# A third decay buffer, an earlier place for a read-back, and a spread of exponentials in a perceiver block's state-space stage

## The edit

The decay gets a third buffer. It lies over tiles that are dead by then (`shared` holds biases, top values and small tiles of layer 0) and is cleared by GpSimd at p = 64. Decays of half 2 and later are made half an iteration earlier, and wait for the scan three halves back. On VectorE the step size's sum (`add_log`) moves from turn 3 to turn 6 of its iteration, behind the odd half. In the queue the read-back of the first four halves (`load_wide(i, 0)`) is issued straight behind the store, ahead of the B/C load of that slot. Context attention's exponentials, two in each of four slots, become one in each of eight.

```diff
+DECAYS_HELD = 3
...
+        shared = sb("shared", [P, 4 * S])
-        decay = [cut(arena, start, 4, S) for start in (3072, 15360)]
+        decay = [cut(arena, start, 4, S) for start in (3072, 15360)] + [cut(shared, 0, 4, S)]
...
-        top = sb("top", [P, T, TOPK // 8, 8])
+        top = cut(shared, 512, T, TOPK // 8, 8)
...
                         for i in passes(-2, p):
                             store_wide(i)
+                            load_wide(i, 0)
                     if slot == 0:
-                        for i in passes(-1, p):
-                            load_wide(i, 0)
                         for i in passes(0, p):
                             load_wide(i, 1)
...
+                if p == SSM_P[0]:
+                    pool.memset(decay[DECAYS_HELD - 1], 0.0).then_inc(ssm_zeroed, 1)
...
-            def ctx_exp(b, m):
-                if m == 0:
+            def ctx_exp(b, t, m):
+                if m == 0 and t == 0:
                     act.wait_ge(c_nmax, b + 1)
-                for t in range(T):
-                    part = sc[:, t, m * 1024:(m + 1) * 1024]
-                    act.activation(part, part, ACT.Exp, scale=1.0 / 16.0, bias=cmax[:, t:t + 1], accum_out=cden[:, t, m:m + 1]).then_inc(c_exp, 1)
+                part = sc[:, t, m * 1024:(m + 1) * 1024]
+                act.activation(part, part, ACT.Exp, scale=1.0 / 16.0, bias=cmax[:, t:t + 1], accum_out=cden[:, t, m:m + 1]).then_inc(c_exp, 1)
...
-                if n >= 2:
-                    act.wait_ge(scanned, n - 1)
+                if n == DECAYS_HELD - 1:
+                    act.wait_ge(ssm_zeroed, DECAYS_HELD + 1)
+                if n >= DECAYS_HELD:
+                    act.wait_ge(scanned, n - DECAYS_HELD + 1)
...
-                        if 0 <= n < CTX_CHUNKS // 2:
-                            ctx_exp(b, n)
+                        if 0 <= n < CTX_CHUNKS // 2 * T:
+                            ctx_exp(b, n % T, n // T)
...
                         for i, half in halves(0, p, 1):
-                            decays(i, half)
+                            if half == 1:
+                                decays(i, half)
+                        for i, half in halves(-1, p, 0):
+                            if half:
+                                decays(i, half)
...
-                        for i, half in halves(-1, p, 0):
-                            if half:
+                        for i, half in halves(-1, p, 1):
+                            if half > 1:
                                 decays(i, half)
...
                 if turn == 3:
-                    for i in passes(-2, p):
-                        add_log(i)
...
                 if turn == 6:
+                    for i in passes(-2, p):
+                        add_log(i)
```

More of the change, by code:

```diff
@@ L242, in attention @@
         accT = cut(early, 0, GROUPS, S)
-        recip = sb("recip", [P, T, H])
-        chk = sb("chk", [P, T * H])
+        recip = cut(shared, 704, T, H)
+        chk = cut(shared, 736, T * H)
         least = sb("least", [P, 1])
@@ L268, in attention @@
         bk = sb("bk", [P, GROUPS])
-        bv = sb("bv", [P, E])
-        bo = sb("bo", [P, E])
+        bv = cut(shared, 0, E)
+        bo = cut(shared, E, E)
         xn = cut(early, 2560, T, E)
@@ L327, in attention @@
         gK = Vbd
-        gV = sb("gV", [P, HG, D])
+        gV = cut(shared, 640, HG, D)
         gv = sb("gv", [P, HG * VP + 32 - VP])
@@ L335, in attention @@
         gacc = Mpad.rearrange("p c s -> p (c s)")
-        gturn = sb("gturn", [P, T, HG, 32])
+        gturn = cut(shared, 768, T, HG, 32)
         gone = sb("gone", [P, T, HG])
@@ L1310, in _ @@
                 if p == CTX_SLOT[0] // CROSS_PER + 3:
-                    for i in range(2):
+                    for i in range(DECAYS_HELD - 1):
                         pool.memset(decay[i], 0.0).then_inc(ssm_zeroed, 1)
@@ L1501, in decays @@
                 if n == 0:
-                    act.wait_ge(ssm_zeroed, 3)
+                    act.wait_ge(ssm_zeroed, DECAYS_HELD)
                     act.wait_ge(a_ready, 1)
-                if n >= 2:
-                    act.wait_ge(scanned, n - 1)
+                if n == DECAYS_HELD - 1:
+                    act.wait_ge(ssm_zeroed, DECAYS_HELD + 1)
+                if n >= DECAYS_HELD:
+                    act.wait_ge(scanned, n - DECAYS_HELD + 1)
                 for j in range(4):
-                    ins = act.activation(decay[n % 2][:, j, 1:S], dt4[k][:, j, 1:S], ACT.Exp, scale=A[:, d, 4 * k + j, q:q + 1])
+                    ins = act.activation(decay[n % DECAYS_HELD][:, j, 1:S], dt4[k][:, j, 1:S], ACT.Exp, scale=A[:, d, 4 * k + j, q:q + 1])
                 ins.then_inc(decay_ready, 1)
@@ L1791, in half_states @@
                 dve.wait_ge(decay_ready, n + 1)
-                dve.tensor_tensor_scan(flat(states), flat(decay[n % 2]), inputs, 0.0, ALU.mult, ALU.add).then_inc(scanned, 1)
+                dve.tensor_tensor_scan(flat(states), flat(decay[n % DECAYS_HELD]), inputs, 0.0, ALU.mult, ALU.add).then_inc(scanned, 1)
                 if not driven:
```

## The computation

```python
# context attention, one head of 256
attn = softmax(q @ k.T / 16); out = attn @ v          # 256 queries, 4096 keys
# Mamba, forward on one half of the channels, backward on the other
dt = softplus(x_dbl[..., :8] @ dt_proj_w.T + dt_proj_b)
def step(h, ins):                                      # 256 steps
    dA = exp(dt_t[..., None] * A)                      # 256 channels x 16 states
    h = h * dA + (dt_t * u_t)[..., None] * B_t[:, None, :]
    y = einsum('bdn,bn->bd', h, C_t)
```

## Baseline

| | before |
|---|---|
| median of 3 runs | 1611.13 us (1600.27 to 1615.33) |
| profiled execution | 1608.1 us, span 1606.5 us |
| TensorE matmuls busy | 1375.3 us (86%) |
| VectorE busy | 1252.1 us (78%) |
| ScalarE busy | 975.3 us (61%) |
| GpSimd busy | 417.3 us (26%) |
| DMA | 132.68 MB, mean 83 GB/s |
| mean granted clock of TensorE | 0.909 |

### Its profile

One profiled execution on the slowest core, in us unless ns is written; L12 is line 12 of the kernel. 1 busy time (PEld: TensorE's weight loads), 2 busy tenths in 40 slices (PEclk: granted clock), 3 DMA queues, 4 the chain that ended last, 5 costly groups with the idle time before them and its releaser, 6 DMA issues. The chain is left out here.

```text
span 1606.5 us, 31639 instructions
## 1 busy us (share of the span) xinstructions
PE 1375.3 (86%) x11762; PEld 854.2 (53%) x11762; DVE 1252.1 (78%) x3906; ACT 975.3 (61%) x1579; POOL 417.3 (26%) x315
## 2 busy tenths in 40 slices
PE   8999899999999999999968797688759769567846
PEld 4555566666665655666644483475347336323313
DVE  1354179998889998989998999999856775868983
ACT  5778677777677766777743533365475566334430
POOL 4110112322122222212212222221423432432450
PEclk9999999999899999999979898799979979777676
DMA  7877332033203320320104122126345346134220
GB/s 174 207 186 223 55 54 33 23 54 55 28 28 54 54 32 24 54 50 6 41 26 164 46 86 66 53 67 172 110 127 158 99 120 164 49 87 108 82 77 7
DMA packets 96856, 132.68 MB, mean 83 GB/s; under 512 B 20192, under 2 KB 80872, under 8 KB 93744
## 3 DMA queue, kind: packets, MB, share of 16 engines
q1 hardware_dynamic: 96688, 130.50, 32.4%
HBM read 124.95 MB, written 5.51 MB: 81 GB/s over the span
## 5 line engine op out<-in xcount | busy, mean ns | idle before, releaser
L1358 ACT ACTIVATE attn_arena<-ps 128x1024 f32<-128x1024 f32 x512 | 496.6, 1022 | 183.5 <-PE ps L419 182.5
L1958 DVE MATCH_REPLACE8 attn_late<-attn_top,attn_late 128x256 f32<-128x256 f32 x1024 | 411.3, 409 | 0.0
L1955 DVE MAX8 attn_top<-attn_late 128x8 f32<-128x256 f32 x1024 | 381.1, 414 | 28.8 <-ACT attn_late L1382 28.8
L419 PE MATMUL ps<-attn_arena 32*128 32x256 f32 x4096 | 373.6, 405 | 7.0 <-ACT attn_arena L1358 4.2
L419 PEld LDWEIGHTS ps<-attn_arena 32*128 32x128 f32 x4096 | 253.2, 187 | 72.6 <-issue 38.5
L433 PE MATMUL ps<-attn_arena 128*32 128x256 f32 x4096 | 278.1, 388 | 2.4 <-issue 1.8
L1223 POOL TENSOR_SCALAR attn_late<-attn_late 128x512 f32<-128x512 f32 x64 | 95.6, 1494 | 606.7 <-DVE attn_late L1958 606.7
L433 PEld LDWEIGHTS ps<-attn_arena 128*32 128x32 f32 x4096 | 107.8, 109 | 136.7 <-issue 74.2
L1507 ACT ACTIVATE attn_arena<-attn_late,attn_arena 128x255 f32<-128x255 f32 x256 | 107.9, 496 | 76.9 <-DVE attn_late L1792 35.3
L694 PE MATMUL ps<-attn_arena 128*128 128x256 f32 x512 | 133.3, 408 | 20.1 <-ACT attn_arena L1462 20.0
L672 PE MATMUL ps<-attn_arena,attn_q 128*128 128x512 f32 x256 | 134.1, 656 | 17.2 <-ACT attn_arena L1448 11.5
(11 more groups left out here) (239 smaller groups left out, 1617.0 us busy)
## 6 DMA issues: line engine op xcount, KB each, us to landing
attn_arena<-ctxT SPq DMA_DIRECT2D x124, 256.0 KB, 4.6
attn_arena<-ctx SPq DMA_DIRECT2D x32, 512.0 KB, 4.0
attn_late<-rows SPq DMA_DIRECT2D x256, 64.0 KB, 2.3
attn_arena<-ctxV SPq DMA_DIRECT2D x15, 1024.0 KB, 13.0
attn_late<-maskT SPq DMA_DIRECT2D x20, 512.0 KB, 6.7
attn_late<-wide SPq DMA_DIRECT2D x64, 128.0 KB, 3.0
attn_early<-wide SPq DMA_DIRECT2D x64, 128.0 KB, 3.6
attn_arena<-maskT SPq DMA_DIRECT2D x12, 512.0 KB, 13.0
```

The lines of the kernel that those rows point to most:

```text
L419: mm = pe.matmul(ps[:, first + j - 2 * i, u * S:(u + 1) * S], kx[n % 2][rows, k0:k0 + P], qpad[rows, n % GROUPS, b * S:(b + 1) * S], start ...
L1358: act.activation(probs[m % 2][:, 2 * i:2 * i + 2], ps[:, first:first + 2, :], ACT.Exp, scale=1.0 / 16.0).then_inc(exp_done, 1)
L1955: dve.max(top[:, t, turn], s[:, i, t] if turn == 0 else work[:, i, t]).then_inc(picked, 1)
L1958: dve.match_replace(work[:, i, t], top[:, t, turn], s[:, i, t] if turn == 0 else work[:, i, t], LOW).then_inc(picked, 1)
```

## A guess before measuring

VectorE's in-order scans and TensorE's context attention were taken to bound stretches of the state-space stage. Of 42.5 us of VectorE waits (23.7, 12.1, 6.7), 55%, about 23 us, off 1,611 gave 1,588 us, range 1,570 to 1,606 us.

## Timing with the edit

New time over old: 0.991, so faster.

| | before | after |
|---|---|---|
| median of 20 executions each | 1614.76 us (1600.27 to 1627.59) | 1597.24 us (1590.20 to 1613.48) |
| ratio to before | | 0.991, 95% interval 0.9886 to 0.9933 |
| profiled execution | 1608.1 us, span 1606.5 us | 1597.6 us, span 1596.0 us |

A forecast was written before the change was run, and what follows sets the result against it.

The forecast's parts named there:

- the mechanism at the start of a pass: Start of each state-space pass: the step size's DRAM read-back, queued behind a B/C load awaiting GpSimd, no longer waits for it.
- the counted waits: VectorE's waits in the state-space stage: read-back 23.7 us, ScalarE's logarithm 12.1 us, a decay 6.7 us; 42.5 us in all.
- 55%: Estimated share of the 42.5 us of VectorE waits that shortens the kernel, about 23 us.
- a term that won nothing in the stretch of scans: VectorE's wait for ScalarE's logarithm in the state-space passes, 12.1 us, counted as covered by one scan.
- The chance of over 1%: Chance that the whole kernel gets faster by over 1%: 0.63, against 0.30 for within 1%.
- The sum of 23 us: Whole forecast gain, in the state-space stage: 55% of 42.5 us of VectorE waits, taking 1,611 to 1,588 us.
- one scan ahead of the logarithm's sum covers the 12.1 us: State-space passes: a scan placed before the step size's sum hides VectorE's 12.1 us wait for ScalarE's logarithm.
- a saved wait turns into one for TensorE: State-space stretches with TensorE nearly full (45.11 us of 50 from 1,200 us): VectorE's saved waits become waits for TensorE.
- the read-back's term: Start of each state-space pass: VectorE's waits for the step size's read-back from DRAM, 23.7 us in all.
- The way to a slower kernel: The sum's later place delays the store, stalling ScalarE and context loads: eight passes at 2 us, about 1,627 us; chance 0.07 of slower by over 1%.

## Looking back

### Why the prediction came out as it did

**Main cause.** The gain that the profiles show comes from the place of one load in the queue. Read back straight behind its store, the step size no longer waits behind a B/C load (the next half's B and C rows) that waits for GpSimd. With only this edit taken back the changed kernel was slower than before (1.0051, 1.0014 to 1.0089). With this one edit alone the kernel took 1595.98 us against 1609.62 us (0.9929, interval 0.9889 to 0.9969), beside 1599.12 us for the whole change on the same chip; a first set of runs had not separated it from the kernel before (0.9984, 0.9948 to 1.002). The stretch from the first to the last scan separates the kernels without exception: 438.5 to 443.5 us in the six profiles with the edit (a seventh, with the step size's logarithm left out, had 430.2 us), 453.7 to 457.2 us in the three without the edit. So the edit is needed for the gain, and alone it shortens the stretch as much as the whole change; that it alone gives all of the time gained is not shown (below).

**What held.** The time, 1597.24 us, is inside the range of 1,570 to 1,606 us, and the direction and the mechanism at the start of a pass were as predicted: the read-back's wait fell from 23.7 to 12.3 us. That only a share of the counted waits would be won was right. Its size, 55%, was an estimate that no row gave, and it covered for a term that won nothing in the stretch of scans (below), so there is luck in how near the time came.

**The chance of over 1%.** It got 0.63, but the ratio's centre is 0.991, so within 1% is the likelier side; the interval spans the line. The sum of 23 us was too large beside 17.5 us by the medians, 14.5 us by the ratio, and 10.5 us in the profiled stretch.

**The step that failed: "one scan ahead of the logarithm's sum covers the 12.1 us".** The step counted VectorE's wait for ScalarE's logarithm as saved once the sum that needs it runs one scan later. That wait did go, from 12.1 to 2.0 us, but VectorE's wait for TensorE's sums over the states rose from 2.8 to 14.3 us. The prediction had said that a saved wait turns into one for TensorE where TensorE is nearly full. It was not full: where the third pass's step size is made it stood idle for 4.50 us, waiting for a copy by ScalarE, which was busy with the logarithm's run of work and two table loads of 1.28 us. The same run of ScalarE work had held VectorE directly before the change, for 5.47 us at the same place. With the read-back and the sum moved but no third buffer, waits for a decay came to 22.3 us; with the read-back moved but the sum at its old place, the wait for the logarithm to 10.6 us; the stretch stayed at 442 to 444 us each time. Taking the two loads away (with the logarithm left out) cut the wait for the sums to 4.6 us, the stretch to 430.2 us, and the time to 0.9872 of before.

**Of the read-back's term only half went.** It stood in the sum with all its 23.7 us, before the 55%, and fell by 11.4 us. The fifth pass still waits 6.53 us, because its store stands behind a context load that waits for TensorE. The seventh waits 4.09 us, where nothing waited before.

**The way to a slower kernel.** The prediction named as its strongest risk that the sum's later place delays the store. With the read-back in its old place, the later sum raised the read-back's wait from 22.5 to 25.7 us, but the stretch was no longer for it (455.8 us, against 457.2 us with the sum at its old place), and the intervals of the two times overlap (1.0014 to 1.0089 and 0.9975 to 1.005). So the delay is there, but no run shows that it sets the time.

**The third decay buffer and the spread exponentials** brought nothing by themselves (1.0012, 0.9975 to 1.005). Whether they and the sum's place add to the queue place stays open: side by side the medians do not say so, but in pairs of equal granted clock the whole change was 1.7 to 4.1 us shorter than the queue place alone, and put to one clock (0.912) by the slope of about 1.3 us for 0.001 of clock that executions of one kernel show, an estimate, 6 to 8 us shorter (1596.2 against 1602.4 us, and 1595.9 against 1604.3 us). No row shows where. The part of the first gain that lies outside the stretch of scans (17.5 us by the medians, 10.5 us in the profiles) is not explained either. The stretch from the first selection to context attention's first maximum, whose instructions are the same in all these kernels, took between 693.8 and 706.7 us in ten profiles, so single profiles don't resolve it.

### What to carry to other kernels

In a queue that issues in program order, put a transfer that someone will wait for straight behind its own source, and ahead of any transfer whose wait belongs to a slower loop. Before adding up waits of one engine, ask what held each releaser: if two waits lead back to the same run of work on one engine, moving one consumer away only lets the next one wait. An unchanged length of the stretch with a changed name of the wait is the sign of that.

### What the runs showed of the hardware

A short idle time of TensorE cost it more than the idle time. After standing 4.50 us for ScalarE's copy where the third pass's step size is made, in the profile after, its granted clock was half (the lower of its two levels, 1.2 GHz), and eight context products took 3.75 us; in the kernel with the logarithm and its two table loads left out it stood 1.80 us at that point, kept its full clock of 2.4 GHz, and the same eight took 1.97 us. By windows, granted clock third from the end, after:

```profile
1195.00:1198.00 3.00, 3.00 (x22) 2.09 (x21) 2.21 (x2) 2.10 (x4) 2.30 (x1) 1.00 0.34 92
...
1203.50:1207.30 3.80, 3.74 (x12) 2.58 (x16) 0.00 (x0) 2.00 (x5) 1.45 (x1) 0.50 0.00 0
```

Without the logarithm:

```profile
1199.80:1202.00 2.20, 2.19 (x16) 1.58 (x16) 0.40 (x1) 1.95 (x5) 1.72 (x1) 1.00 0.93 292
```

So the lower clock cost about 2.2 us there: 1.8 us in the products, and 0.4 us in the sums behind them (1.08 us for 0.64 us). The two table loads of the step size's logarithm and of the decay behind it are together 2.57 us, but more than that came back without them. The start of ScalarE's run of work there and the scan that ends the wait, without the logarithm:

```profile
1194.73 0.48 ACT L1487 ACTIVATE attn_early<-ps,attn_arena 128x256 f32<-128x256 f32 x1 [3.48 <-PE ps L733]
```

```profile
1202.47 2.29 DVE L1800 TENSOR_TENSOR_SCAN attn_late<-attn_shared,ps 128x1024 f32<-128x1024 f32 x1 [2.27 <-PE ps L747]
```

From the start of that run to the scan it took 7.74 us, against 12.67 us in the profile after (1,195.77 to 1,208.44 us). Of the 4.93 us between them the loads are 2.57 us, and the clock about 2.2 us.
